# A fourth buffer for layer 1's attention weights, and another order of the steady phase

## The edit

The number of weight buffers goes from 3 to 4, for all phases. In SCHEDULE the same stages come in another order, with one exception: the stage ("mask", 4, 0) is gone, so that GpSimd does that product instead of VectorE, 15 a steady phase instead of 14. Runs of "values1" and "denominators1" without another of TensorE's stages between them are 8 instead of 11. The orders of the first and of the last phase are as before.

```diff
--- before.py
+++ after.py
@@ -42,7 +42,7 @@
 MASKED = -1e18
 MAX_FLOOR = -1e17
 ADJ_MIN = 1e-8
-WEIGHT_BUFFERS = 3
+WEIGHT_BUFFERS = 4
 LN_EPS = 1e-5
 TINY = 1e-30
 DMA = 16
@@ -71,28 +71,28 @@
 ]
 
 SCHEDULE = [
-    ("reciprocal", 1, 0), ("skip_back",), ("split", 0), ("split", 1), ("max1", 1, 0), ("reciprocal", 1, 1),
-    ("max1", 1, 1), ("q0", 0), ("q0", 1), ("scores1", 0, 0), ("bias",), ("u", 0), ("reciprocal", 1, 2),
-    ("scores1", 0, 1), ("u", 1), ("scores1", 1, 0), ("reciprocal", 1, 3), ("u", 2), ("max0", 0),
-    ("normalise", 1), ("scores1", 1, 1), ("max0", 1), ("u", 3), ("high_output", 1), ("max0", 2),
-    ("scores1", 2, 0), ("low_output", 1), ("max0", 3), ("max1", 1, 2), ("max1", 1, 3), ("scores1", 2, 1),
-    ("floor",), ("project",), ("skip_back",), ("max1", 1, 4), ("max1", 1, 5), ("shift0",), ("max1", 1, 6),
-    ("stats1",), ("max1", 1, 7), ("values1", 0), ("values1", 1), ("max1", 1, 8), ("max1", 1, 9),
-    ("denominators1", 0), ("scores0", 0), ("scores0", 1), ("skip_back",), ("output",), ("scores0", 2),
-    ("scores1", 3, 0), ("scores0", 3), ("norm1",), ("max1", 1, 10), ("residual",), ("max1", 1, 11),
-    ("max1", 1, 12), ("denominators1", 1), ("denominators1", 2), ("max1", 1, 13), ("max1", 1, 14),
-    ("max1", 1, 15), ("context0", 0), ("scores1", 3, 1), ("mrow1", 1), ("context0", 1), ("context0", 2),
-    ("scores1", 4, 0), ("values1", 2), ("scores1", 4, 1), ("mask", 4, 0), ("context0", 3),
-    ("scores1", 5, 0), ("denominators1", 3), ("sums_w", 0), ("stats0",), ("norm0",), ("reciprocal", 0, 0),
-    ("values1", 3), ("denominators1", 4), ("reciprocal", 0, 1), ("scores1", 5, 1), ("sums_v", 0),
-    ("transpose", 0), ("mask", 5, 0), ("scores1", 6, 0), ("values1", 4), ("transpose", 1),
-    ("scores1", 6, 1), ("skip_front",), ("values1", 5), ("reciprocal", 0, 2), ("reciprocal", 0, 3),
-    ("q1", 0), ("k1", 0), ("normalise", 0), ("scores1", 7, 0), ("denominators1", 5), ("max1", 0, 0),
-    ("max1", 0, 1), ("max1", 0, 2), ("scores1", 7, 1), ("q1", 1), ("high_output", 0), ("max1", 0, 3),
-    ("max1", 0, 4), ("max1", 0, 5), ("denominators1", 6), ("clip",), ("values1", 6), ("max1", 0, 6),
-    ("max1", 0, 7), ("k1", 1), ("max1", 0, 8), ("denominators1", 7), ("max1", 0, 9), ("max1", 0, 10),
-    ("values1", 7), ("max1", 0, 11), ("max1", 0, 12), ("max1", 0, 13), ("v", 0), ("max1", 0, 14),
-    ("sums_w", 1), ("max1", 0, 15), ("low_output", 0), ("v", 1), ("mrow1", 0), ("sums_v", 1),
+    ("split", 0), ("split", 1), ("bias",), ("max1", 1, 0), ("q0", 0), ("reciprocal", 1, 0), ("q0", 1),
+    ("reciprocal", 1, 1), ("u", 0), ("scores1", 0, 0), ("max1", 1, 1), ("u", 1), ("reciprocal", 1, 2),
+    ("scores1", 0, 1), ("reciprocal", 1, 3), ("max0", 0), ("scores1", 1, 0), ("u", 2), ("scores1", 1, 1),
+    ("skip_back",), ("normalise", 1), ("high_output", 1), ("max0", 1), ("scores1", 2, 0), ("max0", 2),
+    ("u", 3), ("skip_back",), ("floor",), ("low_output", 1), ("max0", 3), ("scores1", 2, 1), ("max1", 1, 2),
+    ("max1", 1, 3), ("max1", 1, 4), ("project",), ("max1", 1, 5), ("max1", 1, 6), ("shift0",),
+    ("skip_back",), ("stats1",), ("values1", 0), ("denominators1", 0), ("output",), ("max1", 1, 7),
+    ("max1", 1, 8), ("max1", 1, 9), ("scores0", 0), ("scores1", 3, 0), ("norm1",), ("scores0", 1),
+    ("scores0", 2), ("scores0", 3), ("max1", 1, 10), ("max1", 1, 11), ("max1", 1, 12), ("values1", 1),
+    ("denominators1", 1), ("max1", 1, 13), ("max1", 1, 14), ("max1", 1, 15), ("residual",), ("context0", 0),
+    ("scores1", 3, 1), ("mrow1", 1), ("context0", 1), ("context0", 2), ("scores1", 4, 0),
+    ("denominators1", 2), ("scores1", 4, 1), ("context0", 3), ("stats0",), ("skip_front",), ("norm0",),
+    ("scores1", 5, 0), ("denominators1", 3), ("sums_w", 0), ("mask", 5, 0), ("reciprocal", 0, 0),
+    ("scores1", 5, 1), ("values1", 2), ("denominators1", 4), ("values1", 3), ("sums_v", 0),
+    ("scores1", 6, 0), ("transpose", 0), ("transpose", 1), ("scores1", 6, 1), ("reciprocal", 0, 1),
+    ("reciprocal", 0, 2), ("values1", 4), ("denominators1", 5), ("scores1", 7, 0), ("reciprocal", 0, 3),
+    ("q1", 0), ("k1", 0), ("values1", 5), ("values1", 6), ("max1", 0, 0), ("normalise", 0), ("max1", 0, 1),
+    ("max1", 0, 2), ("max1", 0, 3), ("scores1", 7, 1), ("q1", 1), ("max1", 0, 4), ("max1", 0, 5), ("clip",),
+    ("k1", 1), ("max1", 0, 6), ("max1", 0, 7), ("max1", 0, 8), ("low_output", 0), ("denominators1", 6),
+    ("values1", 7), ("denominators1", 7), ("max1", 0, 9), ("max1", 0, 10), ("max1", 0, 11),
+    ("high_output", 0), ("v", 0), ("sums_v", 1), ("sums_w", 1), ("max1", 0, 12), ("max1", 0, 13),
+    ("max1", 0, 14), ("max1", 0, 15), ("v", 1), ("mrow1", 0),
 ]
 
 LAST = [
```

## The program it belongs to

```python
# layer 0
scores = einsum('bod,bid->boi', x @ Wq + bq, x @ Wk + bk) / 16
attn = where(adj == 0, 0, softmax(where(adj == 0, -1e18, scores)))
x = layer_norm(x + (attn @ x) @ Wc)
# layer 1, 8 heads
logits = einsum('bhqd,bhkd->bhqk', q, k) / sqrt(32) + log(clip(adj, 1e-8))
out = (softmax(logits) @ v) @ Wo.T + bo
return layer_norm(x + out)
```

## Baseline

| what | before |
|---|---|
| time, median of 3 (lowest to highest) | 1225.13 us (1222.51 to 1558.84) |
| profiled execution: its time, span | 1222.59 us, 1220.8 us |
| TensorE matmuls busy | 1146.4 us, 94% |
| VectorE, GpSimd, ScalarE busy | 934.1 us (77%), 738.0 us (60%), 524.4 us (43%) |
| one stretch of 73 us in the steady part (620 to 693 us): TensorE, VectorE, ScalarE, GpSimd busy | 71.05, 57.25, 32.53, 48.11 us |
| granted clock of TensorE in that stretch | 1.00 |
| one steady phase, start to start of the same products (593.19 and 664.54 us) | 71.35 us |
| last stretch (from 1143 us, 78 us): TensorE, VectorE, GpSimd busy | 48.78, 52.41, 35.30 us |
| ScalarE's wait for a weight buffer (a sum of values), from 1140 us on | 7.4 us, once |

### Its profile

One profiled execution on the slowest core, in us unless ns is written; L12 is line 12 of the kernel. 1 busy time (PEld: TensorE's weight loads), 2 busy tenths in 40 slices (PEclk: granted clock), 3 DMA queues, 4 the chain that ended last, 5 costly groups with the idle time before them and its releaser, 6 DMA issues.

```text
span 1220.8 us, 21304 instructions
## 1 busy us (share of the span) xinstructions
PE 1146.4 (94%) x6474; PEld 684.3 (56%) x6474; DVE 934.1 (77%) x1733; ACT 524.4 (43%) x1021; POOL 738.0 (60%) x353
## 2 busy tenths in 40 slices
PE   7789999999999999999999999999999999999883
PEld 6555564656556465564656556464655646565431
DVE  4465877969687796968779696877969688796874
ACT  3233444445344444534444453444445344444431
POOL 1026486584848658484865848487584848757462
PEclk9889999999999999999999999999999999999887
DMA  3051331405132140513314051331405133140310
GB/s 130 1 139 35 107 85 45 129 17 143 46 108 82 43 129 17 142 48 107 82 41 131 17 140 50 106 84 41 132 17 139 50 103 86 39 133 17 90 31 17
DMA packets 69652, 94.67 MB, mean 78 GB/s; under 512 B 14081, under 2 KB 32769, under 8 KB 69634
## 3 DMA queue, kind: packets, MB, share of 16 engines
q1 hardware_dynamic: 69634, 94.44, 27.5%
HBM read 35.40 MB, written 8.39 MB: 36 GB/s over the span
## 4 chain that ended last, share of the span: by engine, by line
PE 40%; DVE 23%; POOL 18%; issue 12%; ACT 5%; DVEq 0%; POOLq 0%; DMA 0%; ACTq 0%; SPq 0%
PE misc L609 11%; DVE mx L1026 8%; POOL PR L1168 8%; PE scores L730 6%; PE misc L631 4%; PE misc L619 3%; POOL z L1182 3%; POOL res L1151 3%; PE misc L661 2%; PE misc L709 2%; DVE PR L1011 2%; PE values L753 2%; PE values L775 2%; DVE K1L L990 2%; DVE sums_w L1073 2%
## 5 line engine op out<-in xcount | busy, mean ns | idle before, releaser
L1168 POOL TENSOR_TENSOR PR<-PR,CLIP 128x1024 f32<-128x1024 f32 x217 | 543.3, 2528 | 372.8 <-ACT PR L868 372.8
L1026 DVE TENSOR_REDUCE mx<-misc 128x1 f32<-128x512 f32 x512 | 322.4, 680 | 92.7 <-PE misc L709 92.4
L868 ACT ACTIVATE PR<-scores 128x512 f32<-128x512 f32 x512 | 279.2, 601 | 226.6 <-PE scores L730 217.8
L730 PE MATMUL scores<-QS,KS 97*128 97x512 f32 x512 | 196.4, 460 | 9.0 <-issue 3.5
L753 PE MATMUL values<-PR,V 128*32 128x512 f32 x1024 | 133.2, 603 | 14.5 <-DVE PR L1011 14.4
L753 PE MATMUL denominators<-PR,ones 128*32 128x512 f32 x1024 | 133.9, 605 | 0.8 <-DVE z L1092 0.3
L730 PEld LDWEIGHTS scores<-QS,KS 97*128 97x128 f32 x512 | 89.6, 193 | 68.3 <-ACT PR L868 36.3
L709 PE MATMUL misc<-K1H,Q1H 32*128 32x512 f32 x512 | 119.4, 500 | 6.7 <-DVE K1L L990 1.6
L687 PE MATMUL misc<-U,P 128*128 128x257 f32 x512 | 121.8, 386 | 0.0
L1073 DVE RECIPROCAL sums_w<-sums_w 128x128 f32<-128x128 f32 x128 | 114.0, 924 | 7.0 <-ACT sums_w L881 4.2
L709 PEld LDWEIGHTS misc<-K1H,Q1H 32*128 32x128 f32 x512 | 48.0, 183 | 119.2 <-DVE mx L1026 63.6
(11 more groups left out here) (160 smaller groups left out, 1896.3 us busy)
## 6 DMA issues: line engine op xcount, KB each, us to landing
ADJ<-adj_t SPq DMA_DIRECT2D x16, 1024.0 KB, 6.0
QS<-Q1H SPq DMA_DIRECT2D x256, 64.0 KB, 2.0
KS<-K1H SPq DMA_DIRECT2D x256, 64.0 KB, 2.0
P<-x_t SPq DMA_DIRECT2D x16, 512.0 KB, 3.8
X<-x SPq DMA_DIRECT2D x16, 512.0 KB, 3.7
QS<-Q1L SPq DMA_DIRECT2D x128, 64.0 KB, 2.0
KS<-K1L SPq DMA_DIRECT2D x128, 64.0 KB, 2.0
out<-z SPq DMA_DIRECT2D x16, 512.0 KB, 2.9
```

The lines of the kernel that those rows point to most:

```text
L730: pe.matmul(ST[n][:], KS[:, h, P * k:P * (k + 1)], QS[:, h, :], start=True, stop=True).then_inc(scores_filled, 1)
L868: act.activation(PR[quad % WEIGHT_BUFFERS][:, h, :], ST[n][:], ACT.Exp, scale=SCALE1).then_inc(exp_done, 1)
L1026: dve.tensor_reduce(mx1[:, g, h, t:t + 1], misc_bank(ph, "max1", g, n)[:], AX.X, ALU.max, negate=True).then_inc(misc_drained["dve"], 1)
L1168: pool.tensor_tensor(w, w, clipped, ALU.mult).then_inc(masked_pool, 1)
```

## On the chip

Change in run time: -1.3%.

The kernel took 1208.68 us in the median of four runs (1208.6 to 1213.73 us); the kernel before, in four, 1229.33 us (one of these four, 1558.84 us, is in the median but not in the ratio). The ratio is 0.9868, with a 95% interval of 0.9835 to 0.9901, which is about 16 us; the spans of the two profiled executions are 1220.8 and 1206.9 us, 13.9 us apart.

What follows compares the result with a forecast made beforehand. The prediction took TensorE to set the pace in fourteen steady phases of 71.35 us, busy about 71 of every 73 us. Gains of 13 + 4 + 5 - 4 + 2 = 20 us gave 1205 us, range 1190 to 1220 us.

Steps and rivals of the forecast that it cites:

- GpSimd's added mask: On the chain to layer 0's normalisation: one more 2.4 us mask, 2.25 us idle there; with moved waits, 4 us lost.
- TensorE's wait for VectorE's mask: Before key tile 5's values: masking right after the first layer's normalisation removes the 0.95 us wait per phase, gaining 13 us.
- The wait for ScalarE's rounded input: Before the first query product: ScalarE no longer copies the values' sums just before; 4 of 6.6 us gained.
- Fewer runs of sums: In each steady phase: 8 runs instead of 11, each saved run worth 0.12 us; 0.36 us a phase, 5 us in all.
- The way to a slower kernel: At the normalisation: the added mask delays the transposes by 2.4 us every phase, about 1240 us; slower by over 2%: chance 0.05.
- The last graph: At the end, where ScalarE waited 7.4 us for a buffer: a fourth buffer should give 2 us of it.

## Review

### Why the forecast held, and which of its terms were wrong

The kernel took 1208.68 us; 1205 us was forecast, with a range of 1190 to 1220 us. The time lies in the range, but the sum of 20 us was 4 to 6 us too much (about 16 us by the times, 13.9 us by the profiled executions), and its terms did not come out one by one: one was twice too large, two gave nothing that a run shows, and one was missing. That the total came so close is in part luck.

**The main cause.** A steady phase takes 70.34 us instead of 71.35 us. TensorE, whose list of products sets the pace, now does more of them in a stretch in which it had waited: the one in which layer 0's normalisation passes through VectorE and GpSimd. That stretch now holds one sum more (the values of quad 2) and, at its end, the denominators of quad 5 in place of its values, and a pair of score products more, all in 10.31 us instead of 9.90 us; the stretch ahead of it, without the sum, got 0.90 us shorter (27.46 to 26.56 us), and the one behind it, without the pair of scores, 0.51 us (33.99 to 33.48 us). Two moves were measured apart. With the values of quad 2 put back ahead of the last context product, and three buffers, the phase rose from 70.34 to 70.83 us: half of the gain. VectorE's mask moved ahead of the transposes, alone in the old order, gave 0.43 us (71.35 to 70.92 us). Neither the fourth buffer alone (71.39 us) nor the buffer with the sum moved, but the mask still behind the transposes (71.79 us), gained anything: in the latter the stretch of the normalisation became 0.64 us longer, where a like move with the mask early made it 0.15 us longer. By size the two moves make 0.92 of the 1.01 us, less the 0.29 us that GpSimd's added mask costs; so some 0.4 us a phase come from the order's other moves, which no run separates. Whether three buffers would do with another place for the sum was not tried.

**TensorE's wait for VectorE's mask, put at 13 us.** The forecast counted the whole wait, ahead of the values of quad 5, as gain. The wait of 0.95 us a phase went, as forecast, but the step from the wait to the gain failed. With the mask moved alone the phase fell by 0.43 us, 6 us in fourteen phases: the same products need GpSimd's half of the mask too, and waited 0.5 us for that. Here a wait that is listed under one releaser hid the next one, which came just behind it.

**The wait for ScalarE's rounded input, put at 4 us.** The wait of 0.5 us a phase is gone from the list, and from the transposes of the first group's maxima to the first query product TensorE takes 1.05 instead of 1.75 us. One of the second group's maxima was moved out of there into the next part, which became 0.49 us longer, so that 0.2 us a phase, 3 us, are left. That is read from the two traces and was not tried alone.

**Fewer runs of sums, put at 5 us.** The price was right: without waits, a first sum takes 1.00 us and each that follows at once 0.86 us. With sums joined from 11 runs to 8 in the old order, though, the phase went from 71.35 to 71.50 us. What had stood between the sums had given ScalarE and VectorE time, and 0.5 us of new wait for exponentials, and maxima that wait for reductions, took it all back. In the new order TensorE's busy time is 0.3 us a phase less for the same products, which is near the forecast 0.36 us; whether that is the joined sums, no run shows.

**GpSimd's added mask, put at -4 us.** Right in size. With that one mask back on VectorE, the phase was 70.05 us, 0.29 us less, which is 4 us in fourteen phases. Its 2.4 us fell for the most part into the 2.25 us that GpSimd had been idle, of which 0.20 us are left; the rest shows as TensorE's wait of 0.4 us for the second mask of quad 5. The way to a slower kernel, by which the whole 2.4 us would delay the normalisation, did not come about, because exponentials for the first of these masks were there in time.

**The last graph, put at 2 us by the fourth buffer.** Wrong: from the last steady phase's output projection to the end it took 131.1 us before and 131.2 us after, and as much, 131.2 us, with the new order and three buffers. The wait of 7.4 us for a buffer is gone there, but ScalarE then waits longer for score products, 25.9 us instead of 16.9 us in all. With the fourth buffer alone this part took 133.2 us, but that can't be put down to the buffer: with three buffers and one maximum moved it took 133.2 us too.

**What was missing.** The values of quad 2, moved to where TensorE had waited, were counted only as a joined run. They are worth 0.5 us a phase, 7 us, and in this order they are what the fourth buffer is for. The forecast counted waits and joints one by one; the measured gain is a matter of which stretch a product stands in. That the two errors, 7 us too much for the mask and 7 us left out for this, cancelled is luck.

### What to carry to other kernels

Cut a software-pipelined phase at the points where the pacing engine must wait for others, and count what stands in each stretch: a product moved into a stretch that ends on a wait can be nearly free (here a sum cost such a stretch 0.15 us), but not where something that the wait hangs on stands behind it (there it cost 0.64 us). Take a wait's length in the profile as an upper bound of what its removal gives (here 0.43 of 0.95 us); look for what else the same instruction needs, and when that comes. Test parts of a reordering together as well as alone: here the early mask alone changed the phase by -0.43 us, the fourth buffer alone by +0.04, the joined sums alone by +0.15, the buffer with the late sum by +0.44, and the whole by -1.01 us.

### What the runs showed of the hardware

A run of one to four products of 32 rows (layer 1's maxima, one for each head) takes TensorE 0.43 to 0.44 us from its start to that of the next kind, whatever its number, where VectorE's reductions keep up. For the sums, with 32 columns each, the eight instructions of one sum take 1.00 us in a run of their own, and 1.85 us are needed for sixteen, 2.71 us for twenty-four: 0.86 us for each further eight and 0.13 to 0.14 us for the change of kind. The Trainium skill, in "TensorEngine Tiling (Array Packing)", section "Tiling Modes", says that tiles work independently and that changing the tiling mode, not just the tile, drains TensorE. Both agree with these rows: four maxima of different heads take no longer than one, and a change of kind has a fixed price of 0.13 to 0.14 us.

The profiled execution with the early mask alone had a longer start than the others: its first interval between phases was 80.64 us, against 74.09 us before, at a mean granted clock of 0.84 instead of 0.88 over the first 73 us (TensorE was busy for 59.31 and 57.29 us of them), while from 400 to 800 us the clock was 1.00 in both (2.4 GHz, the upper of its two levels). So its span (1224.7 us) does not measure the change; the length of a phase does.
